# Stack transfers of both sides at once, packed expert numbers and rows by four in an attention and expert kernel

**Profile.** The page is one execution under the profiler, slowest core; times in us unless marked ns, Lnnn a source line. Parts: engine busy times, 40 slices in busy tenths (PEclk is TensorE's granted clock), DMA queues, the critical chain, the costliest instruction groups (busy, mean ns, idle before and its releaser), DMA issues.

```text
span 1310.1 us, 24499 instructions
## 1 busy us (share of the span) xinstructions
PE 1025.5 (78%) x6746; PEld 474.7 (36%) x6747; DVE 860.6 (66%) x1582; ACT 790.1 (60%) x1296; POOL 699.8 (53%) x1029
## 2 busy tenths in 40 slices
PE   3378889898888888888798888887777668888880
PEld 2112223223222222222222222221247557777780
DVE  7377788786887868778787786879313333344445
ACT  2147778776777767677686776866634324444440
POOL 6033152845638456474755747543266666666653
PEclk9669999999999989999999999999888779999995
DMA  8430332323324132332412324130122222244477
GB/s 225 54 61 12 56 54 46 74 63 66 56 53 78 32 67 46 58 64 42 74 37 58 65 50 74 27 60 22 54 58 66 64 74 74 71 134 137 130 198 206
DMA packets 141222, 96.27 MB, mean 73 GB/s; under 512 B 21861, under 2 KB 134610, under 8 KB 141138
## 3 DMA queue, kind: packets, MB, share of 16 engines
q1 hardware_dynamic: 132434, 77.34, 28.6%
q0 software_dynamic: 8704, 17.97, 4.4%
HBM read 40.91 MB, written 28.60 MB: 53 GB/s over the span
## 4 chain that ended last, share of the span: by engine, by line
PE 47%; ACT 10%; issue 10%; POOL 8%; SPq 7%; another core or an unknown queue 7%; DVE 6%; DMA 5%; DVEq 0%; POOLq 0%; ACTq 0%
PE ps L829 12%; ACT probs L1033 9%; PE ps L811 8%; PE ps L802 5%; PE ps L877 5%; PE ps L894 4%; DMA q_st<-shift_l 3%; PE ps L886 3%; DVE maxes L1262 2%; SPq L505 2%; PE ps L751 2%; PE ps L736 1%; PE ps L740 1%; PE ps L731 1%
## 5 line engine op out<-in xcount | busy, mean ns | idle before, releaser
L1262 DVE TENSOR_REDUCE maxes<-ps 128x2 f32<-128x1024 f32 x512 | 615.3, 1222 | 205.2 <-PE ps L802 176.7
L1033 ACT ACTIVATE probs<-ps 128x1024 f32<-128x1024 f32 x512 | 523.9, 1023 | 195.4 <-PE ps L811 166.5
L811 PE MATMUL ps<-q_st,k_st 64*128 64x512 bf16 x1024 | 201.6, 390 | 132.8 <-ACT probs L1033 106.1
L829 PE MATMUL ps<-probs,v_aug 128*32 128x512 f32 x2048 | 277.0, 613 | 0.8 <-ACT o_aug L1029 0.8
L802 PE MATMUL ps<-k_st,q_st 62*128 62x512 bf16 x1024 | 205.0, 398 | 26.2 <-DMA k_st<-k_parts 17.8
L1483 POOL TENSOR_TENSOR shift_h<-shift_n,one 16x128 bf16<-16x128 f32 x64 | 25.0, 391 | 306.3 <-ACT shift_n L1012 306.3
L1378 DVE COPY probs<-ps 88x256 f32<-88x256 f32 x144 | 60.5, 420 | 166.4 <-PE ps L886 82.7
L1529 POOL DMA_INDIRECT xs_d<-h,rows_o x128 | 126.2, 986 | 36.4 <-issue 36.4
L802 PEld LDWEIGHTS ps<-k_st,q_st 62*128 62x128 bf16 x1024 | 49.4, 93 | 253.1 <-issue 144.6
L811 PEld LDWEIGHTS ps<-q_st,k_st 64*128 64x128 bf16 x1024 | 50.7, 93 | 236.6 <-ACT probs L1033 154.9
L877 PE MATMUL ps<-wg_t,probs 128*128 x288 | 81.1, 366 | 42.1 <-ACT probs L1072 27.7
(11 more groups left out here) (216 smaller groups left out, 1336.9 us busy)
## 6 DMA issues: line engine op xcount, KB each, us to landing
q_st<-q_parts SPq DMA_DIRECT2D x192, 64.0 KB
k_st<-k_parts SPq DMA_DIRECT2D x192, 64.0 KB
probs<-ys_d SPq DMA_DIRECT2D x24, 256.0 KB
q_st<-xs_d SPq DMA_DIRECT2D x72, 65.0 KB
k_st<-xs_d SPq DMA_DIRECT2D x72, 65.0 KB
x_r<-L_attn_x SPq DMA_DIRECT2D x16, 256.0 KB
x_d<-x_s SPq DMA_DIRECT2D x16, 256.0 KB, 2.4
probs<-x_d SPq DMA_DIRECT2D x16, 256.0 KB
```

Of the source, the lines that this page charges most:

```text
L811: mm = pe.matmul(ps[:, 2 * EXP_AREA + side, :], k_st[b % 2][rows, j, P * t:P * (t + 1)], q_st[b % 2][rows, j, :], start=True, stop=True)
L829: mm = pe.matmul(ps[VW * i:VW * (i + 1), PV_BANK, :], v_aug[bp % 2][:, hh, GROUP * gp + i, :], probs[:, gp % 2, i, S * hh:S * (hh + 1)], s ...
L1033: act.activation(probs[:, g % 2, pair_at:pair_at + 2, S * t:S * (t + 1)], ps[:, 2 * EXP_AREA:2 * EXP_AREA + 2, :], ACT.Exp, scale=SCALE).t ...
L1262: dve.tensor_reduce(maxes[g % 2][:, :, hh // 2, tile:tile + 1], ps[:, 2 * area:2 * area + 2, :], AX.X, ALU.max).then_inc(maxes_done, 1)
```

**Starting point.**

| | before |
|---|---|
| median of 3 runs | 1317.4 us (1317.07 to 1319.73) |
| profiled execution | 1311.96 us, span 1310.1 us |
| mean granted TensorE clock | 0.934 of full speed |
| busy: PE, DVE, ACT, POOL | 1025.5, 860.6, 790.1, 699.8 us |
| DMA | 141222 packets, 96.27 MB, of them 134610 under 2 KB |
| q_st<-q_parts and k_st<-k_parts | 192 transfers each, 64.0 KB |

**Computes.**

```python
x = L0_attn_x                                  # (16, 512, 128)
sa, ca, ga, sb, cb, gb = ...                   # from silu(c) @ wmod, per batch
h = layernorm(x) * (1 + ca) + sa
q, k, v = h @ Wq.T + bq, h @ Wk.T + bk, h @ Wv.T + bv     # 16 heads, d_k = 8
o = softmax(q k^T / sqrt(8)) v
x = x + ga * (o @ Wo.T + bo)
h = layernorm(x) * (1 + cb) + sb
gating = softmax over the top 2 of h @ gate_w.T           # 8 experts
y = sum_e gating[e] * ((silu(h @ wg[e].T) * (h @ wu[e].T)) @ wd[e].T)
x = x + gb * y
```

**Change tried.** The stack rows are ordered by element and then by part, so that one transfer writes the rows of both sides: 12 transfers of 128 KB per batch in place of 24 of 64 KB. Beside it, x, x1, the results and the output are laid out with four consecutive tokens in one partition (2 KB of one piece in memory in place of four of 512 bytes); six expert numbers are packed into one integer, so that TensorE reads four integers once per pair and takes the numbers out by shift and mask; GpSimd's tile loop is unrolled, without its counting instruction (`gone`), and its scatters in the LATE stretch stand between the result stores; LATE is rearranged over three pairs.

```diff
-STACK_DMAS = 2 * TERMS
+STACK_DMAS = TERMS
...
+PACK, ID_BITS = 6, 3
+PACKS = PAIR // PACK
...
-LATE = ([(NB, k) for k in range(GROUP, NH)] + [(NB + 1, 2), None, None, None, (NB + 1, 3), None]
-        + [(NB + 1, k) for k in range(6, 12)] + [None, (NB + 2, 2)])
-LATE_PAIRS = 2
+LATE = ([(NB, k) for k in range(GROUP, NH)] + [(NB + 1, 2)] + [None] * 4 + [(NB + 1, 3), None]
+        + [(NB + 1, k) for k in range(6, 12)] + [None, None, (NB + 2, 2)])
+LATE_PAIRS = 3
+
+POOL_O, POOL_ROWS, POOL_NORM, POOL_PLACE = 0, 0, LATE.index((NB, 12)) - 1, (LATE.index((NB + 1, 2)) + 1, LATE.index((NB + 2, 2)) + 3)
...
+def rows_by_four(v):
+    return v.rearrange("(p t) d -> p (t d)", t=QT)
...
             def load_x(q):
                 n = NT // 4
-                sp.dma_start(x_all[:, n * q:n * (q + 1), :],
-                             x.rearrange("b (t p) d -> p (b t) d", p=P)[:, n * q:n * (q + 1), :]
+                b = NB // 4
+                sp.dma_start(x_all[:, n * q:n * (q + 1), :].rearrange("p (b t) d -> p b (t d)", t=QT),
+                             x.rearrange("b (p t) d -> p b (t d)", t=QT)[:, b * q:b * (q + 1), :]
                              ).then_inc(x_all_loaded[q], 16)
...
                 for u, part in enumerate(PART_OF[i]):
-                    for lo in (0, SIDE):
-                        sp.dma_start(st[n % 2][lo + DK * u:lo + DK * (u + 1), :, :], parts[lo:lo + SIDE, part, :]
-                                     ).then_inc(stacked[i], 16)
+                    sp.dma_start(st[n % 2][u:P:SIDE // DK, :, :], parts[:, part, :]).then_inc(stacked[i], 16)
...
-                    sp.dma_start(by_tile(y_last[i][:, S * v:S * (v + 1)]), results(NB - SBB + i, None, v)
+                    sp.dma_start(y_last[i][:, S * v:S * (v + 1)], results(NB - SBB + i, None, v)
                                  ).then_inc(last_loaded[i], 16)
...
             def pair(q, d=None):                       # TensorE
+                at_pack = slice(PACKS * (q + 1) - 1, PACKS * (q + 1) + 3) if d is None else bass.ds(d * PACKS + (PACKS * (q + 1) - 1), 4)
+                packs = nc.values_load_multi_w_load_instructions(
+                    tile_experts[:, at_pack], engines=[mybir.EngineType.PE], min_val=0, max_val=NE ** PACK - 1,
...
-                def read_experts(m, back=0):
...
+                def unpack(m):
+                    experts[m] = nc.snap((packs[1 + m // PACK] >> (ID_BITS * (m % PACK))) & (NE - 1), engines=[mybir.EngineType.PE])
...
-                        if m % 4 == 2 and m + 2 < PAIR:
-                            read_experts(m + 2)
                     if m == 0 and i:
-                        read_experts((PAIR - 2) // 4 * 4, 1)
+                        unpack(-2)
+                        unpack(-1)
+                    if i < NTILE and m + 1 < PAIR:
+                        unpack(m + 1)
...
-                    for n, first, burst in ((NB - 2, LATE.index((NB + 1, 2)) + 1, 1), (NB - 1, len(LATE), 2)):
+                    for n, first in zip((NB - 2, NB - 1), POOL_PLACE):
                         if i == first:
                             place_rows(n, None)
-                        if 0 <= i - first < 2 * QT // burst:
-                            scatter(n, None, range(burst * (i - first), burst * (i - first + 1)))
-                    if d is None:
-                        pool.wait_ge(y_taken, i + 1)
-                    else:
-
-                        along(pool, gone_step, lambda q: PAIR * (q - LATE_PAIRS) + m + 1, q, d)
-                        along(pool, y_taken, lambda q: PAIR * q + m + 1, q, d)
-                        pool.tensor_tensor(gone[:, :], one[:, :], one[:, :], ALU.mult).then_inc(gone_step, 1)
+                        later = i - first - 1
+                        if later % 2 == 0 and 0 <= later < 4 * QT:
+                            scatter(n, None, [later // 2])
+                    pool.wait_ge(y_taken, i + 1)
                     pool.indirect_dma_start(ys_d, ...)
```

More of the change, by code:

```diff
@@ L56 @@
 SHIFT = SIDE - 2
+assert SIDE % DK == 0 and TERMS <= SIDE // DK - 2
 VW = 32
-STACK_DMAS = 2 * TERMS
+STACK_DMAS = TERMS
 PRM = 12
@@ L83 @@
 PADDED = -(-PAIR // 4) * 4
+PACK, ID_BITS = 6, 3
+PACKS = PAIR // PACK
+assert PAIR % PACK == 0 and NE == 1 << ID_BITS
 ROW_C, ROW_S, ROW_KEEP, ROW_AT, ROW_BASE, ROW_G = (sum((D, D, 1, 1, NE)[:i]) for i in range(6))
 ROW_N = ROW_G + D
-MAP_TILE, MAP_TRI, MAP_THR, MAP_FILL, MAP_N = (sum((TILES, NE * NE, FULL, NSB * NE)[:i]) for i in range(5))
-MAP_STEPS = 14
+MAP_TILE, MAP_TRI, MAP_THR, MAP_FILL, MAP_PACK, MAP_N = (sum((TILES, NE * NE, FULL, NSB * NE, TILES)[:i]) for i in range(6))
+MAP_STEPS = 16
 ROOT_SEED = float(0x5F3759DF)
-LATE = ([(NB, k) for k in range(GROUP, NH)] + [(NB + 1, 2), None, None, None, (NB + 1, 3), None]
-        + [(NB + 1, k) for k in range(6, 12)] + [None, (NB + 2, 2)])
-LATE_PAIRS = 2
+LATE = ([(NB, k) for k in range(GROUP, NH)] + [(NB + 1, 2)] + [None] * 4 + [(NB + 1, 3), None]
+        + [(NB + 1, k) for k in range(6, 12)] + [None, None, (NB + 2, 2)])
+LATE_PAIRS = 3
+POOL_O, POOL_ROWS, POOL_NORM, POOL_PLACE = 0, 0, LATE.index((NB, 12)) - 1, (LATE.index((NB + 1, 2)) + 1, LATE.index((NB + 2, 2)) + 3)
 COUNT_AT = (NB - 1, 0)
@@ L258, in adaln_block @@
         rows_o = sb("rows_o", [P, 2 * QT], U32)
-        map_area = sb("map_area", [P, 2 * NPAIR * PADDED + NSB * NE + 4 * NE + NE * FULL + NE * NE + TILES * NE + 2 * TILES])
+        map_area = sb("map_area", [P, NPAIR * PADDED + PACKS * (NPAIR + 1) + 4 + LAG * PACKS + NSB * NE + 4 * NE + NE * FULL + NE * NE + TILES * NE + 2 * TILES])
         def parts(area):
@@ L290, in adaln_block @@
         tile_row = part(NPAIR * PADDED)[0:1].bitcast(I32).rearrange("p (q m) -> p q m", m=PADDED)
-        tile_expert = part(NPAIR * PADDED)[0:1].bitcast(I32).rearrange("p (q m) -> p q m", m=PADDED)
+        tile_experts = part(PACKS * (NPAIR + 1) + 4)[0:1].bitcast(I32)
+        packed = part(LAG * PACKS)[0:1]
         fill_row = part(NSB * NE)[0:1].bitcast(I32)
@@ L302, in adaln_block @@
         y_last = y_last + [stack((q_st[1], k_st[1])[i // 2])[:, 2 * S * (i % 2):2 * S * (i % 2 + 1)] for i in range(SBB - len(y_last))]
-        gone = sb("gone", [P, 1])
         rows_met = sb("rows_met", [P, 1])
@@ L362, in adaln_block @@
         filled = sem("filled")
-        gone_step = sem("gone_step")
         x_loaded = [sem(f"x_loaded{i}") for i in range(SLOTS)]
@@ L471, in load_x_a @@
                 b = batch_of(n, d)
-                sp.dma_start(x_a[:, :, :], x[b].rearrange("(t p) d -> p t d", p=P)).then_inc(xa_loaded, 16)
+                sp.dma_start(x_a[:, :, :].rearrange("p t d -> p (t d)"), rows_by_four(x[b])).then_inc(xa_loaded, 16)
                 if n > 1:
@@ L481, in load_x_r @@
                 b = batch_of(n, d)
-                sp.dma_start(x_r[:, :, :], x[b].rearrange("(t p) d -> p t d", p=P)).then_inc(xr_loaded, 16)
+                sp.dma_start(x_r[:, :, :].rearrange("p t d -> p (t d)"), rows_by_four(x[b])).then_inc(xr_loaded, 16)
                 sp.dma_start(prm_t[:, :], prm_d[b]).then_inc(xr_loaded, 16)
@@ L511, in store_x1 @@
                 b = batch_of(n, d)
-                sp.dma_start(x1_d[b].rearrange("(t p) d -> p t d", p=P), x1_s[:, :, :]).then_inc(x1_stored, 16)
+                sp.dma_start(rows_by_four(x1_d[b]), x1_s[:, :, :].rearrange("p t d -> p (t d)")).then_inc(x1_stored, 16)
             def load_row(n, d):
@@ L591, in results @@
             def results(n, d, v):
[L593 to L597, removed]
+                return rows_by_four(ys_d[bass.ds(n * S + v * NB * S if d is None else d * (2 * S) + (n * S + v * NB * S), S), :])
             def load_sums(j, q, d):
@@ L604, in load_sums @@
                 for v in range(2):
-                    sp.dma_start(by_tile(y_sum[j][:, S * v:S * (v + 1)]), results(n, d, v)).then_inc(sums_loaded[j], 16)
-                sp.dma_start(by_tile(x1_l[j]), x1_d[b].rearrange("(t p) d -> p t d", p=P)).then_inc(sums_loaded[j], 16)
+                    sp.dma_start(y_sum[j][:, S * v:S * (v + 1)], results(n, d, v)).then_inc(sums_loaded[j], 16)
+                sp.dma_start(x1_l[j], rows_by_four(x1_d[b])).then_inc(sums_loaded[j], 16)
                 sp.dma_start(gate_l[j], row_d[bass.ds(b, 1), ROW_G:ROW_N].to_broadcast([P, D])).then_inc(sums_loaded[j], 16)
@@ L612, in store_out @@
                 b = n if d is None else d * 2 + n
-                sp.dma_start(out[b].rearrange("(t p) d -> p t d", p=P), by_tile(y_sum[j][:, 0:S])).then_inc(out_stored[j], 16)
+                sp.dma_start(rows_by_four(out[b]), y_sum[j][:, 0:S]).then_inc(out_stored[j], 16)
             def pair(q, d=None):
@@ L664, in _ @@
             for i in range(SBB):
-                sp.dma_start(by_tile(x1_last[i]), x1_d[NB - SBB + i].rearrange("(t p) d -> p t d", p=P)
+                sp.dma_start(x1_last[i], rows_by_four(x1_d[NB - SBB + i])
                              ).then_inc(last_loaded[i], 16)
@@ L675, in _ @@
                 sp.wait_ge(last_step[i], 3)
```

(65 more changed lines are left out.)

**Predicted.** It took queue issue or uneven engine spread to bound the start, queued shift rows to hold attention, and expert-number reads the expert stage. 9 + 7 + 27 + 8 = 51 us off 1317.4 gave 1266 us, between 1225 and 1298 us.

**Outcome.** The kernel now needs 4.7% less time.

The changed kernel takes 1255.8 us (median of 10 runs, 1250.06 to 1259.18), the kernel before in the same call 1317.3 us (10 runs, 1310.74 to 1327.43). The ratio is 0.9525 with a 95% interval of 0.9495 to 0.9555: faster, by about 61 us.

What follows compares the result with a forecast made beforehand.

Steps and rivals of the forecast that it cites:

- The stack load at the start: At the start: twelve stack-transfer issues fewer at about 0.65 us are 8 us, counted as 9 us with a shorter tail.
- the tail: At the start, landing after the last stack issue, 10.30 us before: shorter, which raised the count from 8 to 9 us.
- an uneven spread over the engines: In the stack load at 33 to 66 us: named beside issue as what may set the pace; no size of its own.
- Attention: In the attention loop: half of TensorE's 13.1 us wait for shift rows queued behind the stacks should go, 7 us.
- Experts: In the expert stage: one packed read of expert numbers and spread scatters win back 27 of 47.6 us idle on TensorE.
- pieces of some 2 us of an unknown queue: In the expert stage's chain: pieces of 2.13 us, taken for reads of expert numbers, six per pair of batches.
- Layouts at both ends: First load of x and DMA work at 1275 to 1300 us: 512-byte pieces become 2 KB, some 8 us.
- The way to the other side: Unpacking costs TensorE 0.3 us for each of 144 tiles, 43 us, stacks land no sooner: about 1330 us; slower, chance 0.05.

**Why the prediction was right in sum and wrong in three of its terms.**

Forecast were 1266 us (1225 to 1298 us), faster by 51 us; measured were 1255.8 us, faster by 61 us. The main cause is the stack transfers of q and k: with them alone the old kernel gained 37.5 us (ratio 0.9715, interval 0.9678 to 0.9752), and with the old ones put back the changed kernel lost 45.0 us, of a total of 61.

- **The stack load at the start, forecast 9 us: 16.0 us.** The forecast was 8 us for twelve issues fewer, and those gave 8.1 us. The step that failed is the tail, the landing behind the last issue, counted as 1 us: it fell from 9.8 to 1.9 us, another 7.9 us. The prediction named an uneven spread over the engines as possible and hardly counted it. With the rows of a transfer 8 apart but still 24 transfers, the engine time per KB fell from 127 to 59 ns and the landing from 9.8 to 2.0 us: adjacent rows made the transfers slow. The Trainium skill, SBUF — State Buffer, "Door 1: The DMA port swizzle", says that the rate of a DMA depends on how many of 16 ports its partitions reach, and that bits 2 to 4 and bit 6 of the partition number choose the port. By that rule 8 adjacent rows reach 2 ports, 8 rows that stand 2 or 8 apart 4, the joined 16 rows 8; with its 27.2 GB/s per port the estimates are 54, 109 and 218 GB/s. The runs agree in the order, with 73, 97 and 170 GB/s in the load at the start, and in that 2 apart lands as fast as 8 apart. They do not show more: 73 GB/s lies above its estimate, and the other two are bounded by the issuing as well, as 64 KB per issue of 0.65 us are about 100 GB/s and 128 KB about 200 GB/s.
- **Attention, forecast 7 us: it gave 29.1 us.** The mechanism, shift rows that stand in the queue behind the stacks, was right, the size was not. The step that failed was to count half of the 13.1 us that the waits put down to the shift rows' transfers. TensorE's waits at the transposed scores went from 132.0 to 106.3 us, so 12.6 us went from waits that carry other names, "issue" and the exponentials; that these too were late shift rows is likely, not shown. In the chain of the attention stretch the transfers of the shift rows held 4.3% of 878 us, 38 us, and that came nearer. Shift rows that were ready at 363.99 us were issued at 365.98 us, behind 12 transfers that took 8.97 us to issue and two other loads. Two things shortened that: faster landing, and half as many issues. With the new rows and 12 transfers of 64 bytes added, so that the queue issued 24 again, the gain over the old kernel was 23.7 us in place of 37.5 us. The prediction also counted nothing for TensorE's busy time, which fell by 7.9 us in this stage, at a mean granted clock of 0.99 in place of 0.98.
- **Experts, forecast 27 us: 11.6 us, and not by the step named.** The pieces of some 2 us of an unknown queue were taken for TensorE's reads of expert numbers. The packed numbers alone made the old kernel slower by 0.64% (1322.0 us), and TensorE's idle time in the tail of the stage stayed (25.1 us for 1021 matmuls before, 23.7 us for 984 after). Over the whole stage it fell by 6.8 us, and the busy time by 5.2 us. The gain stays when the old stack transfers are put back into the changed kernel, so it belongs to the rest of the change: the order of the late work, GpSimd's loop and scatters, the layouts. They were not tried apart. Its size is uncertain: five kernels with the old stage took 307.5 to 317.0 us for it, the two with the new one 300.8 and 301.4 us.
- **Layouts at both ends, forecast 8 us: 5.1 us**, 3.1 at the start, where the first stack transfer is issued that much sooner, and 2.0 at the end, in the profiled runs. The layouts were not tried apart from the rest of the change.
- **The way to the other side** (unpacking at 0.3 us for each of 144 tiles, 43 us, and stacks that land no sooner) did not come: the kernel with the packed numbers alone was 8.4 us slower, and the stacks landed five times sooner.

That the sum came near is luck: two misses had opposite signs. The stacks gave more than was counted (16 for the 9 us, 29 for the 7 us), the experts less.

**What to carry to other kernels.**

When a small urgent transfer shares a queue with bulk, look in the chain of waits for how long the small one holds the end, and count both what is issued ahead of it and what still has to land; the wait table alone named only 13.1 of the 29.1 us here. Where a transfer writes few SBUF rows, try rows that are not adjacent: here the same 24 transfers with the same packets cost 59 in place of 127 ns of engine time per KB. A guess at an unnamed wait, like the reads here, is cheap to test by itself before it is given most of an estimate.

**What was not expected of the hardware.**

- A transfer of 128 KB into 16 rows takes SyncE as long to issue as one of 64 KB into 8: 3.84 us for 6 and 7.91 us for 12, 0.64 and 0.66 us each; between transfers of 64 bytes one of 128 KB took 0.58 to 0.62 us and one of 64 bytes 0.60 us. Joining transfers halves the issue time.
- The gain from the order of rows is all there with a step of 2 for the landing (2.0 us, 58 ns per KB), though the kernel with that step gained 9.7 us and the one with a step of 8 gained 24.8 us. Between their profiled runs TensorE's busy time differs by 13.9 us, at a mean granted clock of 0.932 and 0.944; why the clock differs was not found.
- One read and 18 unpackings on TensorE per pair were not cheaper than six reads (8.4 us slower in the whole kernel, at a lower granted clock, 0.924 for 0.934 in the profiled runs).
